# Log-distances from one product, Relu shared out two and two, and results stored batch by batch, in a two-layer decoder on one core

### Which function is being tuned?

```
x = x + L0_attn(layernorm(x))
# gated recurrent attention, 8 heads of 32: q = layernorm(x), k = v = ctx
log_d = lf[t] - lf[s] + i_pre[s]                 # lf: running sum of log_sigmoid(f_pre)
log_d = where(t >= s, log_d, -inf)
m = max(log_d, -1); d_mat = exp(log_d - m)
s_mat = (q @ k.T) / sqrt(32) * d_mat
h = (s_mat @ v) / (max(abs(sum(s_mat)), exp(-m)) + 5e-5)
x = x + rmsnorm(h)
x = x + L0_experts(layernorm(x))
x = x + L1_rwkv(layernorm(x))
# stablemax cross-attention, 16 heads of 16
s = where(scores >= 0, scores + 1, 1 / (1 - scores)); attn = s / sum(s)
x = x + (attn @ v) @ Wo.T + bo
# quantised feed-forward, 256 -> 1024 -> 256
x = x + ffn(layernorm(x))
```

### What does the change do?

Three parts. (1) Recurrent attention: the log-distances of a head come from one product of 384 columns, whose weights `minus` are a constant that picks the rows of one batch and one head and has all keys alike, and whose moving operand is `top3`, the three bf16 parts of `top` (the last 128 queries twice); a second product adds the mask. The key's term is transposed once per group by PE (`own_term`), copied by ACT to `gT`, and added as the bias of the exponential, which becomes two instructions, 256 and 128 columns. `lefts` and `rights` are gone. The 384 columns are now [256 queries of the first keys | 128 queries of the last keys], and scores and values address them so. (2) Cross-attention: ACT's Relu takes heads 2 and 3 of a quad, and DVE's maximum heads 0 and 1; before, ACT took head 3 and DVE heads 0 to 2. (3) `store_everything` is gone; ACT's queue stores the 256 KB of each batch once it has been added.

```diff
 def mlstm_gates(nc, t, d, bank, s):   # DVE
-            (eleven small instructions that fill the table "rows")
+            (four small instructions for "part" and "heads", with two waits)
+            for j in LANES:
+                nc.vector.tensor_scalar(which[:, j, :], heads[:], lane[:, j:j + 1], -1.0, ALU.mult, ALU.mult).then_inc(rows_ready, 1)
+            dve.wait_ge(rows_ready, 2 + LANES4)
             for g in range(GROUPS):
...
+                if g < LANES4:
+                    nc.vector.tensor_copy(s["minus"][:, g], which[:, g, :, None].to_broadcast([P, HEADS, P]))
 def mlstm_heads   # ACT
-                nc.scalar.activation(decay[r][:], DD[r % 2][:, 0:COLS], ACT.Exp).then_inc(decay_ready, 1)
+                g, j, h = q // 8, q // 2 % LANES4, QUAD * (q % 2) + r
+                if q % 8 == 0 and r == 0:
+                    act.wait_ge(gT_ready, g + 1)
+                own = lambda n: gT[g % 2][:, n, j, h:h + 1]
+                nc.scalar.activation(decay[r][:, 0:S], DD[r % 2][:, 0:S], ACT.Exp, bias=own(0))
+                nc.scalar.activation(decay[r][:, late], DD[r % 2][:, late], ACT.Exp, bias=own(1)).then_inc(decay_ready, 1)
...
+                if turned:
+                    nc.scalar.activation(gT[(b // LANES4 + 1) % 2][:], by_lane(DEN[:, S:2 * S]), ACT.Copy).then_inc(gT_ready, 1)
 # PE, distances
-                pe.wait_ge(left_ready, 2 * (LANES4 * (b // LANES4) + j + 1))
-                pe.wait_ge(right_ready, 2 * (HEADS * (b // LANES4) + h + 1))
-                for part in range(2):
-                    nc.tensor.matmul(wide(out), left[part][:, j, 0:P], right[part][:, h, :].rearrange("p (x y) -> p x y", x=2), start=part == 0, stop=False)
-                for part in range(2):
-                    nc.tensor.matmul(out[:, P:S], left[part][:, j, P:S], right[part][:, h, P:S], start=False, stop=False)
-                nc.tensor.matmul(out[:, 0:S], t["identb"][:], t["maskneg"][:], start=False, stop=True).then_inc(dd_raw, 1)
+                pe.wait_ge(top3_ready, b // LANES4 + 1)
+                nc.tensor.matmul(out[:, 0:COLS], minus[:, j, h, :], top3[b // LANES4 % 2][:], start=True, stop=False)
+                nc.tensor.matmul(wide(out), t["identb"][:], t["maskneg"][:].rearrange("p (x y) -> p x y", x=2), start=False, stop=True).then_inc(dd_raw, 1)
...
+            def own_term(g):
+                pe.wait_ge(chain, PREP * g + 2)
+                if g:
+                    pe.wait_ge(em0, g)
+                for n in range(TB):
+                    last = nc.tensor.transpose(DEN[:, S + n * P:S + (n + 1) * P], gg[:, n * P:(n + 1) * P], t["ident"][:])
+                last.then_inc(gT_raw, 1)
 # DVE
                 if part == 2:
...
+                    ch.did(nc.vector.tensor_tensor(lo[:], rest[:], mid[:], ALU.subtract))
+                    ch.did(nc.vector.tensor_scalar(y0[:], hi[:], part_col(0), None, ALU.mult)).see()
+                    ch.did(nc.vector.scalar_tensor_tensor(y1[:], mid[:], part_col(1), y0[:], ALU.mult, ALU.add)).see()
+                    if g > 1:
+                        dve.wait_ge(dd_raw, 8 * QUAD * (g - 1))
+                    nc.vector.scalar_tensor_tensor(top3[g % 2][:, 0:S], lo[:], part_col(2), y1[:], ALU.mult, ALU.add)
+                    nc.vector.scalar_tensor_tensor(top3[g % 2][:, late], lo[:, P:S], part_col(2), y1[:, P:S], ALU.mult, ALU.add).then_inc(top3_ready, 1)
-            def lefts(g, lanes):
...
-            def rights(g, c):
...
 # before the loop of quads, and in it (k = q % 8)
-            lefts(0, range(LANES4))
-            rights(0, 0)
-            rights(0, 1)
...
-                    if g and k == 0:
-                        rights(g, 1)
-                        lefts(g, (3,))
-                    if g + 1 < GROUPS and k == 6:
-                        lefts(g + 1, range(3))
-                    if g + 1 < GROUPS and k == 7:
-                        rights(g + 1, 0)
 def layer1_stablemax
-                nc.scalar.activation(high[n % RING][:, 3].rearrange("p n s -> p (n s)"), bank[3][:], ACT.Relu).then_inc(high3_ready, 1)
+                nc.scalar.activation(flat(high[n % RING][:, 2:4]), t["psum"][:, 2:4, :].rearrange("p r s -> p (r s)"), ACT.Relu).then_inc(upper_ready, 1)
...
-                nc.vector.tensor_scalar(flat(high[n % RING][:, 0:3]), HEADS4[:, 0:3, :].rearrange("p r s -> p (r s)"), 0.0, None, ALU.max).then_inc(high_ready, 1)
+                nc.vector.tensor_scalar(flat(high[n % RING][:, 0:2]), HEADS4[:, 0:2, :].rearrange("p r s -> p (r s)"), 0.0, None, ALU.max).then_inc(high_ready, 1)
 def ffn_down   # ACT
+            for b in range(B):
+                tiles = slice(b * TB, (b + 1) * TB)
+                act.wait_ge(x_done, b + 1 + PAIR)
+                act.dma_start(rows_out[:, tiles, :], t["X"][:, tiles, :]).then_inc(x_out, 16)
+            act.wait_ge(x_out, 16 * B)
-def store_everything(nc, t, out):
...
```

More of the change, by code:

```diff
@@ L364 @@
 COLS = 3 * P
[L365 to L368, removed]
+PARTS = 3
 def layer0_mlstm(nc, t, d, bank):
@@ L375, in layer0_mlstm @@
         sb = lambda n, shape, dt=FP: ctx.enter_context(nc.sbuf_tensor("b_" + n, shape, dt))
-        s = {"pre": sb("pre", [P, 2, GROUPS, S]), "queries": nc.dram_tensor("queries", (B, P, DC, S), FP).ap(), "rows": sb("rows", [P, ROW_COLS]),
+        s = {"pre": sb("pre", [P, 2, GROUPS, S]), "queries": nc.dram_tensor("queries", (B, P, DC, S), FP).ap(), "part": sb("part", [P, PARTS]), "minus": sb("minus", [P, LANES4, HEADS, P], BF),
              "gain": sb("gain", [P, D]), "pick": sb("pick", [P, 2, 32]), "one": sb("one", [P, S]), "zero": sb("zero", [P, S]), "tiny": sb("tiny", [P, 1])}
@@ L389, in mlstm_gates @@
         gw, gc, bias, bias2 = sb("gw", [P, 6, 2, 32]), sb("gc", [P, DC, 2, 32]), sb("bias", [P, 2]), sb("bias2", [P, 2])
-        low, high, ends, lane = sb("low", [P, 2 + 2 * HEADS]), sb("high", [P, 2 + 2 * HEADS]), sb("ends", [P, 2]), sb("lane", [P, LANES4])
+        low, high, heads, lane = sb("low", [P, 2 + 2 * HEADS]), sb("high", [P, 2 + 2 * HEADS]), sb("heads", [P, HEADS]), sb("lane", [P, LANES4])
+        which = sb("which", [P, LANES4, HEADS])
         z = [sb(f"z{j}", [P, TB, D]) for j in LANES]
@@ L398, in mlstm_gates @@
         halves = lambda b: b[:].rearrange("p (c s) -> p c s", c=DC)
-        ROW_LOADS = 9
+        ROW_LOADS = 8
         block = ctx.enter_context(nc.Block())
@@ L404, in _ @@
             sp.dma_start(gw[:], d["gw"]).then_inc(w_in, 16)
-            for dst, src in ((bias, "gbias"), (low, "grows"), (ends, "emask"), (lane, "bheads"), (s["gain"], "outnorm")):
+            for dst, src in ((bias, "gbias"), (low, "grows"), (lane, "bheads"), (s["gain"], "outnorm")):
                 sp.dma_start(dst[:], d[src]).then_inc(rows_in, 16)
@@ L450, in _ @@
             nc.vector.tensor_scalar(bias[:], bias[:], 1.0 / CAP, None, ALU.mult).then_inc(bias_ready, 1)
[L451 to L462, removed]
+            nc.vector.tensor_copy(s["part"][:, 0:1], low[:, 0:1])
+            nc.vector.tensor_scalar(s["part"][:, 1:2], low[:, 1:2], -1.0, None, ALU.mult)
+            nc.vector.tensor_copy(s["part"][:, 2:3], high[:, 0:1])
+            nc.vector.tensor_tensor(heads[:], low[:, 2:2 + HEADS], low[:, 2 + HEADS:2 + 2 * HEADS], ALU.add).then_inc(rows_ready, 1)
+            dve.wait_ge(rows_ready, 1)
+            nc.vector.tensor_tensor(heads[:], heads[:], high[:, 2 + HEADS:2 + 2 * HEADS], ALU.add).then_inc(rows_ready, 1)
+            dve.wait_ge(rows_ready, 2)
+            for j in LANES:
+                nc.vector.tensor_scalar(which[:, j, :], heads[:], lane[:, j:j + 1], -1.0, ALU.mult, ALU.mult).then_inc(rows_ready, 1)
+            dve.wait_ge(rows_ready, 2 + LANES4)
             for g in range(GROUPS):
@@ L536, in mlstm_heads @@
         R4 = range(QUAD)
-        rows_, gain, pick, one, zero, tiny = (s[n] for n in ("rows", "gain", "pick", "one", "zero", "tiny"))
+        sign, minus, gain, pick, one, zero, tiny = (s[n] for n in ("part", "minus", "gain", "pick", "one", "zero", "tiny"))
         soft, cum, gg, top, gm = (sb(n, [P, S]) for n in ("soft", "cum", "gg", "top", "gm"))
[L539 to L542, removed]
+        rest, y0, y1 = (sb(n, [P, S]) for n in ("rest", "y0", "y1"))
+        hi, mid, lo = (sb(n, [P, S], BF) for n in ("hi", "mid", "lo"))
+        top3 = [sb(f"top3{k}", [P, COLS], BF) for k in range(2)]
+        gT = [sb(f"gT{k}", [P, TB, LANES4, HEADS]) for k in range(2)]
         em = [sb(f"em{k}", [P, TB, LANES4, HEADS]) for k in range(2)]
@@ L551, in mlstm_heads @@
         den, neg, rden, rden2, ss, rms, scale = (sb(n, [P, TB, HEADS]) for n in ("den", "neg", "rden", "rden2", "ss", "rms", "scale"))
-        names = ("soft0", "soft", "chain", "left", "right", "mT", "em0", "em", "c_free", "dd", "decay", "sc", "sm", "pv", "oT", "bt", "o",
+        names = ("soft0", "soft", "chain", "top3", "gT_raw", "gT", "mT", "em0", "em", "c_free", "dd", "decay", "sc", "sm", "pv", "oT", "bt", "o",
```

(78 more changed lines are left out.)

20 lines of the change are left out of this document (6 added, 14 removed).

### What did one profiled run look like?

How to read it: one execution, slowest core, us unless ns; L and a number is a source line. 1 busy time by engine, 2 the same in 40 slices (tenths; PEclk the granted TensorE clock), 3 DMA queues, 4 the chain that set the end, 5 groups by cost and what they waited for, 6 DMA issues and landing times. The chain is left out here.

```text
span 3500.6 us, 59258 instructions
## 1 busy us (share of the span) xinstructions
PE 2881.6 (82%) x21574; PEld 2242.5 (64%) x21575; DVE 2244.7 (64%) x3999; ACT 1523.6 (44%) x2532; POOL 672.4 (19%) x640
## 2 busy tenths in 40 slices
PE   4999877777655599999689889699999998276896
PEld 3777655555455488888677778466666665155785
DVE  4555567777644211111389998699999998787542
ACT  1333344343311122222255555488888887188000
POOL 0111112332346200000332220211111110000600
PEclk9999988888855799999899999899999999599998
DMA  3000241111132444444311110000000000044434
GB/s 115 1 1 1 100 144 56 55 47 55 38 126 96 147 144 141 143 144 144 108 45 37 37 37 1 26 14 14 13 14 11 13 14 4 38 186 186 167 146 167
DMA packets 109966, 260.13 MB, mean 74 GB/s; under 512 B 15040, under 2 KB 52928, under 8 KB 101056
## 3 DMA queue, kind: packets, MB, share of 16 engines
q1 hardware_dynamic: 91712, 204.85, 16.8%
q0 software_dynamic: 18048, 52.45, 4.5%
HBM read 169.17 MB, written 88.08 MB: 73 GB/s over the span
## 5 line engine op out<-in xcount | busy, mean ns | idle before, releaser
L1764 DVE TENSOR_SCALAR e_low<-bank 128x2048 f32<-128x2048 f32 x128 | 292.9, 2288 | 38.0 <-PE bank L1636 34.8
L1158 ACT ACTIVATE cx_h<-bank,c_b 128x256 f32<-128x256 f32 x288 | 120.7, 470 | 410.0 <-PE bank L1113 410.0
L1113 PE MATMUL bank<-cx_zT,cx_w 128*128 128x256 f32 x1152 | 262.6, 381 | 2.1 <-DMA cx_w<-cw_dram 1.2
L1124 PE MATMUL bank<-c_w,cx_h 128*128 x1152 | 260.4, 379 | 0.0
L1588 ACT ACTIVATE e_low<-e_low 128x2048 f32<-128x2048 f32 x128 | 245.1, 1914 | 2.1
L1585 ACT ACTIVATE e_low<-e_low 128x2048 f32<-128x2048 f32 x128 | 243.6, 1903 | 0.0
L1113 PEld LDWEIGHTS bank<-cx_zT,cx_w 128*128 128x128 f32 x1152 | 220.2, 191 | 32.9 <-DMA cx_w<-cw_dram 1.6
L2130 PE MATMUL bank<-f_wout,fd_q 128*128 128x256 f32 x1024 | 223.3, 381 | 20.5 <-DVE fd_q L2149 20.5
L1124 PEld LDWEIGHTS bank<-c_w,cx_h 128*128 128x128 f32 x1152 | 213.4, 190 | 26.1
L2130 PEld LDWEIGHTS bank<-f_wout,fd_q 128*128 128x128 f32 x1024 | 195.9, 191 | 47.8 <-DVE fd_q L2149 20.8
L1765 DVE TENSOR_SCALAR e_high<-bank 128x1536 f32<-128x1536 f32 x128 | 223.6, 1747 | 0.0
(11 more groups left out here) (362 smaller groups left out, 6679.1 us busy)
## 6 DMA issues: line engine op xcount, KB each, us to landing
cx_w<-cw_dram SPq DMA_DIRECT2D x72, 512.0 KB, 3.5
hidden<-fu_h SPq DMA_DIRECT2D x32, 1024.0 KB, 3.9
fd_h<-hidden SPq DMA_DIRECT2D x32, 1024.0 KB, 4.8
cx_rows<-expert_rows SPq DMA_DIRECT2D x72, 256.0 KB, 3.4
slot_y<-cx_y POOLq DMA_DIRECT2D x72, 256.0 KB, 2.5
X<-x_dram SPq DMA_DIRECT2D x4, 2048.0 KB, 16.0
g_cT<-ctxT_dram SPq DMA_DIRECT2D x32, 256.0 KB, 5.2
queries<-g_qT SPq DMA_DIRECT2D x32, 256.0 KB, 6.0
```

The lines of the kernel that those rows point to most:

```text
L1113: last = nc.tensor.matmul(H[k][f // 2][:, (f % 2) * GROUP_ROWS:(f % 2 + 1) * GROUP_ROWS], w1[k][:, c, f * P:(f + 1) * P], zT[k][:, c, :], ...
L1124: last = nc.tensor.matmul(Y[k][:, n * D:(n + 1) * D], h[k][:, f, n * P:(n + 1) * P], w2[:, bass.ds(e, 1), f, :].rearrange("p o d -> p (o d ...
L1158: nc.scalar.activation(h[k][:, f, :], H[k][f // 2][:, (f % 2) * GROUP_ROWS:(f % 2 + 1) * GROUP_ROWS], ACT.Gelu, bias=b1[:, bass.ds(e, 1), ...
L1764: nc.vector.tensor_scalar(flat(low[n % RING][:]), HEADS4.rearrange("p r s -> p (r s)"), -1.0, 0.0, ALU.mult, ALU.max).then_inc(neg_ready, 1)
```

### How long did it take before?

| item | value |
|---|---|
| PE, DVE, ACT, POOL busy | 82%, 64%, 44%, 19% of the span |
| L603, exponential of 384 columns, heads stage | x256, 487 ns each, 131.9 us idle before it |
| L612, ACT copy of 256 columns | 378 ns each |
| L761, L770: lefts and rights | 64 and 128 instructions in the stage's window, 47.1 and 68.6 us busy |
| L1764, low half of the stablemax, 2048 columns | x128, 2288 ns each |
| last addition to X (DVE L2155) | starts 3472.29, 0.75 us |
| store of X (SP L2180), 4 DMAs of 2 MB | issued from 3473.98 |

### What was predicted before the run?

It took a ring of PE, ScalarE and VectorE, filling no engine, to bound the heads stage, and PE the changed cross-attention. 3502 - 55 (recurrent attention) - 10 (cross-attention) - 23 (final store) = 3414 us, between 3386 and 3442.

### Faster or slower?

The kernel now needs 2.2% less time.

The changed kernel takes 3424.72 us (median of 8 runs, 3420.98 to 3427.43) against 3503.18 us before (8 runs): ratio 0.9775, 95% interval 0.9764 to 0.9786, that is 78.5 us less. The profiled execution took 3424.96 us, with a span of 3423.3 us.

What follows compares the result with a forecast made beforehand.

Steps and rivals of the forecast that it cites:

- forecast 55: Recurrent attention: 60 us over seven groups and 7 at the start gained, 8 and 4 us lost; sum -55 us.
- forecast 10: Cross-attention: VectorE loses 69 us of work, ScalarE gains 56, PE then binds; 10 us less.
- forecast 23: End of kernel: stores batch by batch leave only the last 256 KB, 3 to 4 us; 23 us less.
- the largest term: Heads stage: without VectorE's operand writes, 8.6 us a group saved, 60 us over seven, and 7 us at the start.
- a term with the wrong sign: Heads stage: exponential split in two, less what two products in place of five give back, costs 8 us.
- its 8 us for the split exponential: Heads stage: 256 and 128 columns take 0.64 us, costing 0 to 0.5 us a batch less shorter products; 8 us.
- the two items that were to cost 8 us together: Heads stage: the exponential in two instructions, and two products in place of five giving some back; 8 us net cost.
- the 4 us that the prediction put on the new copies and the transposed terms: Recurrent attention: new copies in the gates stage and the transposed terms cost 4 us.
- the wait that it had in mind: Cross-attention: ScalarE, at 92%, now releases half of the score banks, so 10 of at most 25 us come back.
- 25 us as the most: Cross-attention: PE binds, so at most its idle 3.6% of 710 us, 25 us, can come back.

### Why was the prediction right, and where its terms were off?

The forecast was 3414 us with a range of 3386 to 3442 and faster; 3424.7 us was measured. All three parts gained, in about the forecast shares: 50 us in the recurrent attention (forecast 55), 10 in the cross-attention's loop from the first to the last clipping of scores (forecast 10), 24.5 at the end (forecast 23). Against them stand 7 us in stretches whose code is the same (4.2 between the two attentions, 2.8 in the start of the cross-attention). That the 55 us came so near is in part luck: the largest term was 20 us too high, and a term with the wrong sign made up for 12 of it.

**Main cause.** The largest part of the gain is that VectorE no longer writes the operands of the log-distance products. These 24 instructions a group of four batches stood, in three places, between VectorE's multiplications of scores and exponentials (the weighings), in the ring in which PE, ScalarE and VectorE wait for each other. With these writes put back as work that nobody reads, the kernel took 3471.85 us, 47.1 us more than the changed kernel's 3424.72, and the heads loop took 469.3 us against 420.0. The prediction had priced them at 8.6 us a group and 7 us at the start, 67 us in all: six writes at 3.0 us, eight at 1.6 and ten at 4.0, each stay of VectorE less the wait that the next weighing would have had anyway. Between the kernel with the writes and the changed one the traces show, from weighing to weighing in most groups, 9.5 against 7.3 us for the quad with the six writes, 6.5 against 5.6 us for the eight and 9.2 against 5.1 us for the ten, so 2.2, 0.9 and 4.1 us. The quad after the ten then runs faster, 5.9 against 7.1 us, since after a long stay the other engines stand ready, and the prediction did not take that off. Over all eight quads a group costs 6.1 us, and at the start the first weighing comes 4.7 us later, not 7. In the trace before the change the quad after the ten writes took 5.7 us in most groups, as in the kernel with the writes.

**Products.** The prediction counted PE's shorter work, two products with 640 columns in place of five with 1024, only as something taken off inside its 8 us for the split exponential. With three products of 128 columns added again in front of each head's two, the kernel took 3445.46 us, 20.7 us more. So the two items that were to cost 8 us together gave about 4 us. PE's products for a head were on the ring: before the change, where two heads followed each other behind a wait, the second exponential started 0.04 us after the end of its products, 0.44 us after the first, though ScalarE could have started it after 0.37 us. The distances of the last two heads of a quad are issued only after the scores of the quad, and the exponential and the weighing of the same head follow. The granted clock adds to it: it averaged 0.84 of full over the heads loop before the change, 0.88 after it, and 0.80 with the operand writes put back. In the changed kernel, when PE takes up its transposes after 3.5 us without work, a product of 384 columns takes 0.50 to 0.53 us at the lower level (1.2 GHz), against 0.33 us at the higher one (2.4 GHz):

```profile
687.36 1.08 PE L728 MATMUL bank<-ident,b_oT 128*128 128x128 f32 x6 [3.49 <-ACT b_decay L607]
...
689.03 0.53 PE L670 MATMUL bank<-b_top,b_minus 128*128 128x384 bf16 x1
...
692.51 0.33 PE L670 MATMUL bank<-b_top,b_minus 128*128 128x384 bf16 x1
```

**Exponentials.** The prediction put 8 us on the split of the exponential in two, less the shorter products. With one exponential of 384 columns the kernel took 3408.41 us, so the split costs 16.3 us. The pace was estimated right: 0.64 us a head for both, where the timeline shows 0.61 to 0.63 us. What was mis-sized is how often it is on the path. With a constant in place of the bias column, and still two instructions, the kernel took 3405.88 us, about the same. Where nothing holds ScalarE up, heads follow each other on it after 370 ns with one instruction and a constant (before the change), 463 ns with one and a column, 420 ns with two and a constant, and 607 ns with two and a column each. The costs add up: 93 ns for each column and 50 ns for the second instruction. One instruction in place of two saves ScalarE 144 ns a head and the constants save 187 ns, 37 and 48 us over 256 heads, of which 16 and 19 us were on the ring. In the instruction's own duration the column costs 0.09 us (574 ns against 487 for 384 columns). The Trainium skill, "ScalarE: Activation LUTs", section "What ACT_TABLE_LOAD costs", gives about 93 ns for each pointer operand; the traces here agree, with 87 ns.

The three medians add up: 47.1 + 20.7 - 16.3 = 51.5 us, against 49.7 us that the trace shows up to the end of the heads stage. The agreement is looser than it looks. Read in the traces up to the same point, the three come to 50.7 + 21.6 - 15.6 = 56.7 us; each was undone by itself, never two together, and the 4 us that the prediction put on the new copies and the transposed terms were not measured.

**Cross-attention.** The term was right, 10 us forecast and 9.9 us in the loop, but the wait that it had in mind was not. The prediction took 25 us as the most that PE's idle time could give back and left 10, because ScalarE, 92% busy, now releases half of the score banks. With ScalarE's Relu back at one head of four, VectorE still at two and the third head's positive half left out, the loop took 678.0 us against 693.7, and PE's busy share in a window of 100 us rose from 97.3 to 98.6%. So PE did not yet bind the changed kernel. VectorE's relief alone was worth 703.6 - 678.0 = 25.6 us in the loop, and ScalarE's longer Relu took 15.7 us of it back. (The third head's bank is also free earlier when its positive half is left out; how much that gives was not separated.) Yet PE waited only 1.2 us for the Relu itself, and ScalarE was idle 8% of the time. The engine works in order, and other work stands behind the Relu: the copy of the transposed rows, which PE's key projection needs, came later, and PE's wait for it grew from 5.5 to 21.3 us; it is 6.6 us with the shorter Relu. With that copy moved ahead of the Relu the wait fell to 0.8 us, but the loop only to 684.3 us and the kernel to 3417.08, for PE then waited 9.9 us for VectorE's copies of the weighted values, which it does not do in the changed kernel. The move gives back a bit more than half of the 15.7 us; what would give back the rest stays open.

**The end.** The prediction had the store of all of X, 26 us, shrink to that of the last batch, 3 to 4 us, and it did. The last addition starts at 3419.46 us and the span ends 3.8 us later, against 28.3 us before. The stores of the other batches ran beside a loop that PE fills, 210.0 us against 210.7, so they cost nothing there.

**Stretches with the same code.** The table of stages charges 4.2 us to the steps between the two attentions. Over the eight profiled executions of this study this stretch took 1270.4 to 1275.9 us without any edit to it, and the start of the cross-attention 19.6 to 20.1 us in five of them and 22.3 to 22.8 us in three. In the three longer ones, the changed kernel's among them, PE's first query projection took 3.78 us, with 0.50 of the clock granted; before the change, and in the other four, it took 1.99 us at 1.00. These 7 us are not evidence on the change. Nor are all of the 4.8 us gained before the first exponential: that stretch took 470.7 to 473.5 us in the changed kernel and the six made from it, none of which shortens it, so the gain is 2.0 to 4.8 us.

### What carries over to other kernels?

In a ring of engines, price work that stands between two steps of the ring by putting it back or taking it out alone: reading single stays from a timeline overstated it here, 67 us against 47, since the next turn catches up part. Before a pace is read as an engine's own, look whether the second instruction started right behind the end of what it waits for. Moving work to an engine with idle time delays what stands behind it in that engine's order; look for the small copies that another engine waits for, and try them ahead of the moved work. A store of the whole result at the end can be hidden almost whole where the last loop is bound by another engine, here 24.5 of 28.3 us.

### What did the runs show of the hardware?

Where its input was ready, ScalarE took 370 ns from one exponential of 384 columns to the next with a constant bias and 463 ns with a column as bias; for exponentials of 256 and 128 columns it took 420 ns a pair with constants and 607 ns with a column in each. So the column costs 93 ns in the pace, about as much as in the instruction's duration, and cutting an exponential in two costs 50 ns.

VectorE's bf16 writes of 256 columns take 0.33 us alone and 1.07 to 1.44 us while GpSimd runs its fp32 operations of 512 columns. With the writes put back, the four stretched ones end at 753.04, 754.39, 755.75 and 756.75 us, each 0.08 to 0.09 us after the end of an instruction of GpSimd (752.96, 754.31, 755.66 and 756.66). The trace before the change shows the same lengths in the same place, 1.07 to 1.43 us for four of the six writes from 751.57 us. A third of a microsecond of work became up to four times that, which is why six small instructions held VectorE for 5.2 us. The Trainium skill, "SBUF — State Buffer", section "Who interferes with whom", calls the port pair that the two engines share an exclusive lock; the traces here agree, as the writes stretch by whole instructions of GpSimd (1.08, 1.27, 1.28 and 1.04 us), and GpSimd's second and third start only where the write before them has ended (753.04 and 754.38).
